# A graph network on one core: one-hot masks made in the max phases from a spread table instead of stored in the sum phase

## The chip, the core and the metric

One program runs on 1 core of one Trainium2 chip. The time is the device time of that core in microseconds. A core has TensorE (PE in the profile, its weight loads PEld), VectorE (DVE), ScalarE (ACT), GpSimd (POOL) and SyncE (SP), which run beside each other and wait for each other on semaphores, and DMA queues, which SP and POOL feed here.

## What is computed

Three layers over a graph of 12500 nodes with 96 features and 200000 edges sorted by destination; the reference, cut to its core:

```python
# phase 0: the message of an edge is an MLP of its 17 attributes times x[src]; segment SUM
h = relu(edge_attr @ W1.T + b1);  w = h @ W2.T + b2
agg = segment_sum(w * x[src], dst);  x = layernorm(x + relu(x @ Ws.T + bs + agg @ Wn.T + bn))
# phases 1 and 2: segment MAX of a table m
m = relu(h @ Wp + bp)
agg = segment_max(m[src], dst);  h = h @ Ws + agg @ Wn + b
# phase 1: h = l2norm(relu(h)); phase 2: h = l2norm(h); then x = layernorm(x + h)
```

## The kernel before, in words

The nodes are 98 blocks of 128, the edges 112 batches of 128 partitions x 14 tiles: partition p, tile t of a batch hold one edge. Every phase is 14 rounds J of 8 batches.

**Phase 0 (sum).** For each batch POOL issues 14 indirect gathers of rows of x into a ring of 8 slots (L1352), TensorE makes the edge weights (L1443, L1452), VectorE multiplies them onto the gathered rows (L2026), and TensorE adds the rows up with a one-hot matrix (L1463). Beside this, for every second batch d (56 of them, called dense) phase 0 prepares what the max phases need: a table `low` of 98 x 128 numbers, which says for each of 98 x 128 possible positions which row (0 none, 1 to 128) of a block of 128 nodes is looked up. The low table is stored (L1186), read back spread over all 128 partitions (`spread_low`, `low_bc`, 128x12544 bf16, 3136 KB, L1193), compared with the number of the partition in two halves on VectorE (`mask`, L2005), which gives the one-hot masks of the 98 blocks, and stored (`store_masks`, `a_tab`, 3136 KB, L1180).

**Phases 1 and 2 (max).** Of the 8 batches of a round, 4 (units u = 0 to 3) are gathered in POOL's way: 14 gathers each (L1372), a running max over the 14 tiles on VectorE (`steps`, L2179), and an extraction of the segments' ends by one-hot matmuls (L1563; the one-hots are one VectorE operation of 128x1792, L1914). The other 4 are dense: TensorE multiplies the table m, split into three bf16 parts (`m3_sb`), with the masks of all 4 at once (128x512), block by block. Two blocks make a cell: 6 matmuls (L1546) into one of three product banks; VectorE takes the max of each bank with `acc` (`cells`: first cell L2164, the others L2169). There are 49 cells a round, dealt out over 5 units of 3, 3, 2 and 2 cells with the steps of the gathered batches between. SP loads the masks in chunks of 5 blocks of 4 batches (640 KB, 20 chunks a round, five buffers). Edges that the masks can't hold (second edges to the same position) go through a small gather of their own: 12 gathers a round in unit 4 (`x_ring`, L1382), turned and scanned, extracted (L1608), and joined to the dense rows by `x_carry` (L1617 on TensorE and L2232 on VectorE, three times in turn).

**Order.** Each engine's program is written out by hand: the functions `body_sums` and `body_max` of each engine say what it does in a batch or a unit, in that order, and nothing is moved by a scheduler. POOL's gathers wait for `added_up` (phase 0), `extracted` (L1372) or `x_extracted` (L1382), that is for TensorE to be done with the ring slot. SP issues its DMAs in program order and waits before each for its own condition. Between two phases the node tables of the last round are finished (`tail`) before the gathers of the next phase may read the new m table (`m_tab`).

## Time and profile before

| | before |
|---|---|
| median of 3 runs | 5134.01 us (5127.31 to 5135.74) |
| profiled execution, and its span | 5136.71 us, 5134.9 us |
| busy | PE 4443.0 us (87%), DVE 3599.5 us (70%), POOL 3489.0 us (68%), PEld 66%, ACT 12% |
| granted TensorE clock, mean over the span | 0.783 |
| DMA | 1063.38 MB, mean 207 GB/s |

Phase 0 runs from the start to 2121.8 us (last gather) and a tail; phase 1 begins to gather at 2206 us, phase 2 at 3687 us. A busy time counts an instruction as long as it occupies its engine, also while it is held up inside by something else; "issue" before an instruction is time in which the engine waited for nothing that the profile shows.

### The profile page before, as it was taken

What the parts mean: (1) busy time and instruction counts of PE and PEld (TensorE: products, weight loads), DVE (VectorE), ACT (ScalarE), POOL (GpSimd) and SP (SyncE); (2) the same over time, 40 slices, a digit from 0 to 9 for tenths busy, and PEclk for the clock granted to TensorE, in tenths of its full rate; (3) what the DMA queues carried; (4) which work ended last, traced back from release to release, by engine and by line L of the source; (5) the groups of instructions that cost most, each with busy time, mean ns of one, the idle gap of its engine ahead of it and who ended that gap; (6) DMA issues with size and microseconds to landing.
All of it is one profiled execution on the core that took longest, in us unless ns stands there. A gap on an engine that the chain in (4) does not pass through costs nothing.

```text
span 5134.9 us, 80143 instructions
## 1 busy us (share of the span) xinstructions
PE 4443.0 (87%) x24436; PEld 3395.8 (66%) x24436; DVE 3599.5 (70%) x8328; ACT 607.8 (12%) x1592; POOL 3489.0 (68%) x3477
## 2 busy tenths in 40 slices
PE   6888888878888878579999999999799899899986
PEld 5777777767777767456666666666566666566654
DVE  6576666666666666457777777777577777777775
ACT  1111121111111111100001000100100000000000
POOL 7777777777777777467766666665277776666660
PEclk7555555655565555689999999999799999999997
DMA  5788787887887888876666666666576666666662
GB/s 161 213 249 246 231 255 229 250 252 217 259 240 234 259 226 239 246 246 194 189 194 194 178 185 196 192 177 191 175 198 187 186 193 192 184 176 198 185 182 84
DMA packets 725566, 1063.38 MB, mean 207 GB/s; under 512 B 322417, under 2 KB 620082, under 8 KB 710434
## 3 DMA queue, kind: packets, MB, share of 16 engines
q1 hardware_dynamic: 614338, 889.31, 53.5%
q0 software_dynamic: 110944, 170.63, 17.9%
q8 instruction: 136, 2.23, 0.2%
q14 instruction: 148, 1.21, 0.1%
HBM read 818.08 MB, written 241.51 MB: 206 GB/s over the span
## 4 chain that ended last, share of the span: by engine, by line
PE 43%; DVE 8%; issue 3%; DMA 1%; POOL 1%; ACT 1%; SPq 0%; DVEq 0%; ACTq 0%; POOLq 0%
PE b_ps L1546 30%; PE b_ps L1563 7%; PE b_ps L1608 2%; DVE b_acc L2169 1%; DVE b_x_run L2212 1%; PE b_ps L1427 1%; DVE b_ring L2179 1%; POOL b_ring L1372 1%; PE b_ps L1412 1%; PE b_ps L1553 1%; DMA b_a_sb<-b_a_tab 1%; PE b_ps L1617 1%; DVE b_x_keep L2237 0%; DVE b_node_new L2056 0%; DVE b_t L2099 0%
## 5 line engine op out<-in xcount | busy, mean ns | idle before, releaser
L1546 PE MATMUL b_ps<-b_a_sb,b_m_sb 128*96 128x512 bf16 x8232 | 1957.3, 393 | 117.6 <-DVE b_acc L2164 46.6
L1372 POOL DMA_INDIRECT b_ring<-b_m_tab,b_src_idx x1568 | 1527.7, 974 | 689.9 <-issue 545.8
L1352 POOL DMA_INDIRECT b_ring<-x_rows,b_src_idx x1563 | 1642.5, 1051 | 478.4 <-issue 476.1
L1546 PEld LDWEIGHTS b_ps<-b_a_sb,b_m_sb 128*96 128x96 bf16 x8232 | 1031.1, 128 | 861.0 <-issue 112.0
L2169 DVE TENSOR_TENSOR b_acc<-b_ps,b_acc 96x512 f32<-96x512 f32 x1316 | 901.8, 685 | 484.4 <-PE b_ps L1546 446.0
L1452 PE MATMUL b_ps<-b_w2a_sb,b_hT 97*128 97x96 f32 x3126 | 719.1, 401 | 318.9 <-DVE b_ring L2026 223.3
L1452 PEld LDWEIGHTS b_ps<-b_w2a_sb,b_hT 97*128 97x128 f32 x3126 | 649.6, 304 | 487.7 <-issue 224.4
L1463 PE MATMUL b_ps<-b_ring,b_hot 128*128 128x96 f32 x3126 | 687.6, 390 | 4.1 <-DVE b_ring L2026 4.0
L1463 PEld LDWEIGHTS b_ps<-b_ring,b_hot 128*128 128x128 f32 x3126 | 648.0, 302 | 4.5 <-DVE b_ring L2026 4.5
L1382 POOL DMA_INDIRECT b_x_ring<-b_m_tab,b_x_idx x336 | 317.6, 945 | 355.9 <-issue 255.7
L2179 DVE SCALAR_TENSOR_TENSOR b_ring<-b_ring,b_keep_b 128x96 f32<-128x96 f32 x1456 | 460.4, 316 | 48.8 <-DMA b_ring<-b_m_tab,b_src_idx 10.2
L1563 PEld LDWEIGHTS b_ps<-b_ring,b_hot 128*128 128x128 f32 x3136 | 360.6, 193 | 12.8 <-DVE b_hot L1914 3.0
L1563 PE MATMUL b_ps<-b_ring,b_hot 128*128 128x96 f32 x3136 | 367.4, 275 | 1.6 <-DVE b_hot L1914 1.6
L2005 DVE TENSOR_SCALAR b_a_new<-b_low_bc,b_low_row 128x6272 bf16<-128x6272 bf16 x112 | 208.5, 1863 | 194.5 <-DMA b_low_bc<-b_low_tab 192.9
L2026 DVE TENSOR_TENSOR b_ring<-b_ps,b_ring 128x384 f32<-128x384 f32 (+1 forms) x447 | 223.4, 500 | 155.3 <-DMA b_ring<-x_rows,b_src_idx 127.2
L1759 ACT ACTIVATE b_hT<-b_ps,b_b_sb 96x512 f32<-96x512 f32 (+1 forms) x447 | 244.8, 624 | 707.1 <-PE b_ps L1443 706.9
L1914 DVE TENSOR_TENSOR b_hot<-b_ps,b_end_rel 128x1792 f32<-128x1792 f32 x112 | 225.7, 2015 | 0.0
L1914 DVE TENSOR_TENSOR b_hot<-b_ps,b_rel 128x1792 f32<-128x1792 f32 x112 | 225.4, 2013 | 0.0
L1443 PE MATMUL b_ps<-b_ea_sb,b_w1r_sb 17*96 17x512 f32 (+1 forms) x894 | 200.1, 887 | 10.5 <-ACT b_m_sb L1744 9.8
L1964 DVE TENSOR_SCALAR b_hot_hi<-b_iota_b,b_hi_p,b_low_v 128x98 bf16<-128x98 bf16 x784 | 177.9, 334 | 0.0
L1805 ACT ACTIVATE b_held_in<-b_ps 128x96 f32<-128x96 f32 x112 | 28.0, 250 | 1260.5 <-PE b_ps L1569 1260.5
L1427 PE MATMUL b_ps<-b_wpsa_sb,b_nodeT 97*128 97x192 f32 x392 | 109.7, 447 | 34.6 <-ACT b_self_out L1750 18.6
(177 smaller groups left out, 3518.5 us busy)
## 6 DMA issues: line engine op xcount, KB each, us to landing
...
b_ea_sb<-b_ea SPq DMA_DIRECT2D x112, 256.0 KB
b_ring<-b_m_tab,b_src_idx POOLq DMA_INDIRECT x1568
b_ring<-x_rows,b_src_idx POOLq DMA_INDIRECT x1563
...
```

The costliest lines, as they stand in the source:

```text
L1352: pool.indirect_dma_start(ring[:, s, t, :], None, x_rows, bass.IndirectOffsetOnAxis(src_idx[:, s, t:t + 1], 0)).then_inc(gathered0[s][t // ...
L1372: pool.indirect_dma_start(ring[:, u, t, :], None, m_tab[ph - 1], bass.IndirectOffsetOnAxis(src_idx[:, u, t:t + 1], 0)).then_inc(gathered1[ ...
L1382: pool.indirect_dma_start(x_ring[:, t, :], None, m_tab[ph - 1], bass.IndirectOffsetOnAxis(x_idx[:, t:t + 1], 0)).then_inc(x_gathered, 16)
L1452: mm = nc.tensor.matmul(ps_w[g % 2][:, i * D:(i + 1) * D], hT[:, g, i * P:(i + 1) * P], w2a_sb[:, :], start=True, stop=True)
L1463: mm = nc.tensor.matmul(ps_sum[:, 0:D], hot[:, q, t, :], ring[:, s, t, :], start=t == 0, stop=is_int(b, 0) and t == b_steps(b) - 1)
L1546: mm = nc.tensor.matmul(ps_cell[cell_bank(cell)][0:D, :].rearrange("p (s n) -> p s n", s=ND), m3_sb[:, j, part3, :], a_sb[:, c % ABUF, :, ...
L1563: mm = nc.tensor.matmul(ps_agg[:, 0:D], hot[:, 0, t, :], ring[:, u, t, :], start=t == 0, stop=t == BG - 1)
L1759: nc.scalar.activation(hT[0:D, g, 0:cols], ps_h[g][0:D, 0:cols], ACT.Relu, bias=b1_sb[:, 0:1]).then_inc(h_copied, 1)
L1914: return v.tensor_tensor(to, ps_iota[:, 0:n].unsqueeze(1).to_broadcast([P, g, n]), at.unsqueeze(2).to_broadcast([P, g, n]), ALU.is_equal)
L2026: v.tensor_tensor(rows, ps_w[g % 2][:, 0:n * D], rows, ALU.mult).then_inc(msg_done, 1)
L2169: v.tensor_tensor(acc_end[:, :] if cell == CELLS - 1 else acc[:, :], of, acc[:, :], ALU.max).then_inc(cell_done, 1)
L2179: v.scalar_tensor_tensor(ring[:, u, t, :], ring[:, u, t - 1, :], keep_b[:, u % 2, t:t + 1], ring[:, u, t, :], ALU.mult, ALU.max).then_inc( ...
```

## The change

Phase 0 no longer makes masks. It stores a smaller `low` table of 49 x 128 numbers from 0 to 256 for each dense batch (one number for a pair of blocks), and the 56 spreads, the 112 mask operations and the 56 stores of masks are gone. In the max phases SP reads the table spread over 128 partitions in chunks of 4 cells for 4 batches (`load_low`, 128x4x512 bf16, 512 KB, 13 a round, the last of one cell; two buffers), and VectorE makes the masks of both blocks of each cell from it (`masks`: two TENSOR_SCALAR of 128x2048 a chunk, compared with p+1 and p+129), three chunks ahead of TensorE, after the last cell of a chunk. TensorE then waits for `near_made` and `far_made` in place of a DMA. A fourth product bank is used (`cell_bank`).

Moved or reshaped at the same time: the one-hots of a gathered batch are two VectorE operations of 128x896, after the steps of parts 1 and 2 (`end_hots`), not one at the unit's end; the tables of the small gathers are made inside unit 4 (`x_keeps`, `x_hots`), not after its last cell; the three bf16 parts of phase 1's new table are made a round later, in unit 1 (`splits(J - 2)`); `x_carry` is one step on each engine in place of three in turn; the one-hots of the max phases read iota from SBUF, not from PSUM; some small tables are bf16; the first parts of m3 are loaded during the last round of phase 0; and the loops of SP, ACT and TensorE over the rounds of the max phases are written out.

```diff
-CJ = 5
-CHUNKS = -(-NBLK // CJ)
-ABUF = 5
+CQ = 4
+CHUNKS = -(-CELLS // CQ)
+ABUF = 3
+LBUF = 2
...
 def cell_bank(cell):
-    return 1 if cell == CELLS - 1 else cell % 3
+    return 2 if cell == CELLS - 1 else cell % 4
...
-            def store_masks(d):
-                sp.wait_ge(a_made, d + 1)
-                sp.sem_inc(store_begun, 1)
-                sp.dma_start(a_tab[bass.ds(d, 1), :, :].rearrange("a p n -> (a p) n"), a_new[:, :]).then_inc(a_stored, 16)
...
-            def spread_low(d):
-                if not is_int(d, 0):
-                    sp.wait_ge(a_made, d)
-                sp.wait_ge(low_stored, d * 16 + 16)
-                sp.dma_start(low_bc[:, :], low_tab[bass.ds(d, 1), :].to_broadcast([P, NBLK * P])).then_inc(low_loaded, 16)
...
+            def load_low(g):
+                if g >= LBUF:
+                    sp.wait_ge(near_made, g - LBUF + 1)
+                    sp.wait_ge(far_made, g - LBUF + 1)
+                J, n, at = g // CHUNKS % BT, len(chunk_cells(g)) * P, chunk_cells(g)[0] * P
+                sp.dma_start(low_in[:, g % LBUF, :, 0:n],
+                             low_tab[J * ND:(J + 1) * ND, at:at + n].unsqueeze(0).to_broadcast([P, ND, n])).then_inc(low_loaded[g % LBUF], 16)
...
             def tail():
                 load_nodes(BNC - 1)
                 if ph == 0:
-                    store_masks(NX - 2)
-                    spread_low(NX - 1)
                     store_rows(BNB - 1, rows_out[:, 1, :])
...
-        def mask(d, h):
-            half = slice(h * CELLS * P, (h + 1) * CELLS * P)
...
-            last = v.tensor_scalar(a_new[:, half], low_bc[:, half], low_row[:, 0:1], None, ALU.is_equal)
...
+        def masks(g):
+            n = len(chunk_cells(g)) * P
+            dve.wait_ge(low_loaded[g % LBUF], 16 * (g // LBUF + 1))
+            if g >= ABUF:
+                dve.wait_ge(cell_ready, cells_through(g - ABUF))
+            v.tensor_scalar(a_sb[:, g % ABUF, 0, :, 0:n], low_in[:, g % LBUF, :, 0:n], near_row[:, 0:1], None, ALU.is_equal
+                            ).then_inc(near_made, 1)
+            v.tensor_scalar(a_sb[:, g % ABUF, 1, :, 0:n], low_in[:, g % LBUF, :, 0:n], far_row[:, 0:1], None, ALU.is_equal
+                            ).then_inc(far_made, 1)
...
             def x_carry(F):
-                for i in range(1, ND):
-                    dve.wait_ge(carry_made, F * (ND - 1) + (turn * (ND - 1) + i))
-                    v.tensor_tensor(rows_x[:, i, :], ps[i % 2][:, 0:D], rows_x[:, i, :], ALU.max).then_inc(rows_ready, 1)
+                dve.wait_ge(carry_made, F + (turn + 1))
+                v.tensor_tensor(flat(rows_x[:, 1:ND, :]), ps[0][:, 0:(ND - 1) * D], flat(rows_x[:, 1:ND, :]), ALU.max
+                                ).then_inc(rows_ready, ND - 1)
```

Where instructions stand. First SyncE's queue at the end of phase 0, in the tail, before the change (`b_rows_out` are the sums of the last batch, `b_agg` the sums of the last nodes):

```order
L1186 DMA b_low_tab<-b_low_sb 98x128
L1143 DMA b_xT_sb<-xT 96x896
L1147 DMA b_res_in<-x_pm 128x672
L1180 DMA b_a_tab<-b_a_new 128x12544
L1193 DMA b_low_bc<-b_low_tab 128x12544
L1130 TENSOR_LOAD bounds_i
L1130 ISA x2
L1135 ISA
L1135 DMA b_agg_tab<-b_rows_out 128x96
L1138 DMA b_agg<-b_agg_tab 128x7x96
```

The same place after the change:

```order
L1205 DMA b_low_tab<-b_low_sb 49x128
L1166 DMA b_xT_sb<-xT 96x896
L1170 DMA b_res_in<-x_pm 128x672
L1153 TENSOR_LOAD bounds_i
L1153 ISA x2
L1158 ISA
L1158 DMA b_agg_tab<-b_rows_out 128x96
L1161 DMA b_agg<-b_agg_tab 128x7x96
```

The two large transfers of masks that stood ahead of the last rows' store are gone. Second VectorE in one unit of a max phase (u = 2), before (L2169 cells, L2179 steps, L1914 the one-hots):

```order
L2169 TENSOR_TENSOR b_acc<-b_ps,b_acc 96x512 x3
L2179 SCALAR_TENSOR_TENSOR b_ring<-b_ring,b_keep_b 128x96 x4
L2169 TENSOR_TENSOR b_acc<-b_ps,b_acc 96x512 x2
L2179 SCALAR_TENSOR_TENSOR b_ring<-b_ring,b_keep_b 128x96 x4
L2169 TENSOR_TENSOR b_acc<-b_ps,b_acc 96x512 x2
L2179 SCALAR_TENSOR_TENSOR b_ring<-b_ring,b_keep_b 128x96 x2
L2205 TENSOR_TENSOR b_rows_out<-b_ps,b_head_add 128x96
L1914 TENSOR_TENSOR b_hot<-b_ps,b_end_rel 128x1792
```

The same stretch after (L2187 cells, L2200 steps, L2026 and L2028 the masks, L1936 the one-hots):

```order
L2187 TENSOR_TENSOR b_acc<-b_ps,b_acc 96x512
L2026 TENSOR_SCALAR b_a_sb<-b_low_in,b_near_row 128x2048
L2028 TENSOR_SCALAR b_a_sb<-b_low_in,b_far_row 128x2048
L2187 TENSOR_TENSOR b_acc<-b_ps,b_acc 96x512 x2
L2200 SCALAR_TENSOR_TENSOR b_ring<-b_ring,b_keep_b 128x96 x4
L1936 TENSOR_TENSOR b_hot<-b_iota,b_end_rel 128x896
L2187 TENSOR_TENSOR b_acc<-b_ps,b_acc 96x512 x2
L2026 TENSOR_SCALAR b_a_sb<-b_low_in,b_near_row 128x2048
L2028 TENSOR_SCALAR b_a_sb<-b_low_in,b_far_row 128x2048
L2200 SCALAR_TENSOR_TENSOR b_ring<-b_ring,b_keep_b 128x96 x4
L1936 TENSOR_TENSOR b_hot<-b_iota,b_end_rel 128x896
L2187 TENSOR_TENSOR b_acc<-b_ps,b_acc 96x512 x2
```

Between two cells of a chunk's border there now stand two masks, and the one-hots stand in the middle of the unit in halves.

## Rows read from the trace of the kernel before

**Rows 1.** The page, span in 40 slices: TensorE clock granted, tenths of full speed.
```profile
PEclk7555555655565555689999999999799999999997
```

**Rows 2.** The page, costliest groups: instruction | busy us, mean ns | idle us before, releaser.
```profile
L1546 PE MATMUL b_ps<-b_a_sb,b_m_sb 128*96 128x512 bf16 x8232 | 1957.3, 393 | 117.6 <-DVE b_acc L2164 46.6
L1372 POOL DMA_INDIRECT b_ring<-b_m_tab,b_src_idx x1568 | 1527.7, 974 | 689.9 <-issue 545.8
L1352 POOL DMA_INDIRECT b_ring<-x_rows,b_src_idx x1563 | 1642.5, 1051 | 478.4 <-issue 476.1
...
L2169 DVE TENSOR_TENSOR b_acc<-b_ps,b_acc 96x512 f32<-96x512 f32 x1316 | 901.8, 685 | 484.4 <-PE b_ps L1546 446.0
...
L2005 DVE TENSOR_SCALAR b_a_new<-b_low_bc,b_low_row 128x6272 bf16<-128x6272 bf16 x112 | 208.5, 1863 | 194.5 <-DMA b_low_bc<-b_low_tab 192.9
```

**Rows 3.** Windows: start and end, length, busy us (x) by engine, granted clock, DMA share, GB/s.
```profile
1100.00:1200.00 100.00, 92.23 (x462) 82.60 (x462) 62.16 (x157) 16.31 (x36) 77.50 (x74) 0.50 0.84 253
...
2723.20:3437.00 713.80, 670.21 (x3728) 458.82 (x3727) 542.42 (x1115) 64.83 (x210) 465.18 (x476) 0.95 0.68 189
4080.00:4884.90 804.90, 738.50 (x4088) 496.50 (x4088) 623.63 (x1466) 50.92 (x168) 543.15 (x563) 0.95 0.67 187
```

**Rows 4.** One line's instructions, L1352: shortest, median and longest ns, first and last start.
```profile
L1352 POOL DMA_INDIRECT b_ring<-x_rows,b_src_idx x1563: 940/944/3867, 4.2 to 2121.8; - x196
```

**Rows 5.** Timeline, two stretches of phase 0: start us, us, engine and instruction.
```profile
1496.87 1.94 POOL L1352 DMA_INDIRECT b_ring<-x_rows,b_src_idx  x1 [0.30 <-issue]
...
1499.12 2.42 POOL L1352 DMA_INDIRECT b_ring<-x_rows,b_src_idx  x1 [0.30 <-issue]
...
1533.12 2.10 POOL L1352 DMA_INDIRECT b_ring<-x_rows,b_src_idx  x1 [0.30 <-issue]
...
1533.25 1.85 DVE L2005 TENSOR_SCALAR b_a_new<-b_low_bc,b_low_row 128x6272 bf16<-128x6272 bf16 x1 [2.00 <-DMA b_low_bc<-b_low_tab]
...
1535.53 2.42 POOL L1352 DMA_INDIRECT b_ring<-x_rows,b_src_idx  x1 [0.30 <-issue]
```

**Rows 6.** Timeline of phase 1, a shorter TENSOR_SCALAR between gathers.
```profile
2902.89 0.98 POOL L1372 DMA_INDIRECT b_ring<-b_m_tab,b_src_idx  x1 [0.30 <-issue]
2903.25 0.51 DVE L2079 TENSOR_SCALAR b_t<-b_t 128x672 f32<-128x672 f32 x1
...
2904.18 1.29 POOL L1372 DMA_INDIRECT b_ring<-b_m_tab,b_src_idx  x1 [0.30 <-issue]
```

**Rows 7.** Timeline from phase 0 to phase 1; SPq rows are when SyncE issues a DMA.
```profile
2138.22 3.62 DVE L2005 TENSOR_SCALAR b_a_new<-b_low_bc,b_low_row 128x6272 bf16<-128x6272 bf16 x2 [5.97 <-DMA b_low_bc<-b_low_tab]
...
2145.30 0.33 SPq L1160 DMA_DIRECT2D b_m_tab<-b_m_out  x1
...
2148.95 0.36 SPq L1180 DMA_DIRECT2D b_a_tab<-b_a_new  x1
...
2156.95 0.36 SPq L1135 DMA_DIRECT2D b_agg_tab<-b_rows_out  x1
2174.30 3.62 DVE L2005 TENSOR_SCALAR b_a_new<-b_low_bc,b_low_row 128x6272 bf16<-128x6272 bf16 x2 [28.96 <-DMA b_low_bc<-b_low_tab]
2174.47 0.38 SPq L1138 DMA_DIRECT2D b_agg<-b_agg_tab  x1
...
2177.96 1.70 PE L1405 MATMUL b_ps<-b_ident,b_agg 128*96 128x128 f32 x7 [44.13 <-DMA b_agg<-b_agg_tab]
```

**Rows 8.** Waits over 8 rounds of phase 2: engine, line <- releaser: total us, times, longest.
```profile
POOL b_ring L1372 <- issue: 133.3, 436, 0.5
...
POOL b_x_ring L1382 <- PE b_ps L1608: 85.6, 7, 14.1
...
PE b_ps L1546 <- DVE b_acc L2164: 29.9, 8, 3.7
...
PE b_ps L1546 <- DVE b_acc_end L2169: 19.8, 8, 2.5
```

253 lines of the change are left out of this document (135 added, 118 removed).

## The prediction

> **What bounds the kernel now.** I read the page first, then phase by phase, since the three phases have different limits: phase 0 takes 2122 us, the two max phases with their tails the other 3013 us.
>
> Phase 0. The costliest groups [rows 2] give POOL's gathers L1352 1642.5 us busy and 476.1 us idle before them, all of it "issue": time in which nothing was waited for. The view of that one line [rows 4] puts the last gather at 2121.8 us, and 1642.5 + 476.1 = 2118.6 is that whole stretch. POOL never waits for anybody, so its gathers set phase 0's length: 2121.8 / 112 = 18.94 us a batch. They are slower than they need be: the median gather takes 0.944 us [rows 4], the mean 1.051 [rows 2]. The timeline shows where the difference is [rows 5]: gathers beside a mask operation of VectorE take 1.94, 2.42, 2.10 and 2.42 us. VectorE's own idle time before its masks (192.9 us for `low_bc`) [rows 2] costs nothing here. TensorE is the next limit: 92.23 us busy in 100 at a granted clock of 0.50 [rows 3], that is at the lower of its two levels (1.2 GHz); all through phase 0 the slices show 0.5 to 0.7 [rows 1].
>
> Max phases. The windows of 7 and 8 whole rounds [rows 3] give rounds of 713.8 / 7 = 102.0 us in phase 1 and 804.9 / 8 = 100.6 us in phase 2. TensorE is busy 95.7 and 92.3 us of them, VectorE 77.5 and 78.0. TensorE sets the pace with small holes: of 8.3 us idle in a phase 2 round, 29.9 / 8 = 3.7 come at the first cell, which waits for VectorE and its bank, and 19.8 / 8 = 2.5 at the last [rows 8]. POOL is busy 543.15 / 8 = 67.9 us, and between gathers stands an issue gap of 133.3 / 436 = 0.306 us; it also waits 85.6 / 8 = 10.7 us a round for L1608 [rows 8]. So three engines are near 100 us, and what the change puts on VectorE has to be counted against all three.
>
> **Phase 0: the masks go.** 112 operations and 112 transfers are removed. What remains of a gather's time when its mask is gone is the excess over 0.944: 1.00, 1.48, 1.16 and 1.48, mean 1.28 us [rows 5]. 108 of the 112 masks stand beside gathers (the last two batches' stand in the tail [rows 7]): 108 x 1.28 = 138 us. The upper bound is the whole excess of the line, 1642.5 - 1563 x 0.944 = 167 us, the lower that of the two shortest, 108 x 1.0 = 108. I take 138: the sampled pairs are what a typical mask does. POOL's pace is then 18.94 - 138/112 = 17.7 us a batch. TensorE at its lower clock needs 0.9223 x 18.94 = 17.5 us, so it is now 0.2 us away from being the limit; I take off 5 us for places where it is. The ring of 8 slots lets POOL run ahead, and the smaller low table (49 wide one-hots for 98) shortens VectorE's work, which isn't on the path.
>
> **The tail of phase 0.** SyncE's queue had two 3136 KB transfers ahead of the last rows' store. In the trace [rows 7] VectorE waits 5.97 us and spends 3.62 on two masks ahead of the node work that ends in the store at 2145.30; without them that store goes at 2145.3 - 9.6 = 2135.7. From there the small DMAs took 3.65 us to 2148.95; the rows' store follows at once, at 2139.4, not at 2156.95. The load of `b_agg` waited until 2174.47, behind the mask transfers; no row shows how long it takes without them. I take 2 us for the store to land (1 to 6), and then the 3.5 us from the load to TensorE: 2144.9 in place of 2177.96, a gain of 33 us (28 to 34). Nothing else on this chain changes.
>
> **Start of phase 1.** TensorE no longer waits for chunks of 640 KB, the first parts of m3 come earlier, and the tails have a shorter `x_carry`. For this I take 6 us together, an estimate without a row of its own, between 0 and 20.
>
> **Max rounds: 26 masks on VectorE.** No row has the operation at 2048 elements. The pair of 128x6272 without gathers took 3.62 us [rows 7], 1.81 each. With about 0.14 of that as fixed, it streams at 1.67 us for 6272, so 2048 elements take 0.68 us and the small ones of 512 elements 0.28. 24 x 0.68 + 2 x 0.28 = 16.9 us a round. Splitting the one-hots in two adds another fixed part for each of 4, some 0.6. VectorE then has 78.0 + 17.5 = 95.5 us of work in a round: no longer hidden as a matter of course, but below 100.6.
>
> The same operations hold POOL up. In phase 0 a mask of 1.85 us cost a gather 1.28 us, 0.69 of its length. Then 16.9 x 0.69 = 11.7 us a round. POOL's work without them is 68 gathers x (0.944 + 0.306) = 85.0, and with the excess it has today (67.9 - 563/8 x 0.944 = 1.5) 86.5: it comes to 98.2 us. Bounds: a TENSOR_SCALAR of 0.51 us beside a gather of 0.98 [rows 6] speaks for as little as 0.04 a mask, 87.5 us a round; a pair in a row that each time costs the larger sampled excess, 13 x 1.48 = 19.2, gives 105.7. I take 98.2, since the form is that of phase 0 and not of the short float32 operation.
>
> TensorE keeps its 92.3 and 95.7 us. The fourth bank and the one-hots moved away from the unit's end shorten its holes at the first and last cell (6.2 us a round). With work of 95.5, 98.2 and 92.3 us on three engines that wait for each other I put 0.8 on the largest: rounds of 99.0 in phase 2, 1.6 less than now. In phase 1, where TensorE has 3.4 us more, I take 100.3, 1.7 less. For the 26 rounds outside the two first ones: 26 x 1.65 = 43 us. SyncE moves 512 KB x 13 in place of 640 KB x 20 a round; at a DMA share of 0.67 [rows 3] neither is a limit.
>
> Who waits for whom is seen in one pair: the mask that starts at 1533.25, after its gather began at 1533.12, still takes 1.85 us, and the gather grows to 2.10 [rows 5]. VectorE is not held up. So I add no waiting to VectorE's 95.5; were it held up for half a gather each time, that is the second half of rival 4, with 5150. A rule of the Trainium skill, page "SBUF — State Buffer", section "Who interferes with whom", says that VectorE's two-port modes and GpSimd share a port pair, that whoever issues first holds it for the whole instruction, and that the other fully blocks: by it masks would also wait for gathers. The row at 1533.25 agrees with a lock, but not with the order of waiting.
>
> **Sum.** 5136.7 (the profiled execution) - 133 (138 less 5) - 33 - 6 - 43 = 4921.7. The profiled execution lies 2.7 us above the median, 5134.0; taking that off, 4919, which I round to **4920**.
>
> **The rivals.**
> 1. *TensorE takes over phase 0.* For it: 92% busy at clock 0.50, all through the phase. If it keeps even half of today's idle time, it needs (92.23 + 3.9)% of 18.94 = 18.2 us a batch, and the gain is 112 x 0.74 = 83 us in place of 133: **4970**. Against it: slices with 0.6 and 0.7 [rows 1], which would leave room.
> 2. *The max rounds get longer.* VectorE and POOL, now loaded to 95 and 98 us, hold each other and TensorE up more than the 0.8 us that I allow: rounds of about 104, between my sum and POOL's upper bound of 105.7. 28 rounds x 4.3 us more: **5040**.
> 3. *POOL is barely held up.* With the 87.5 us of the lower bound, VectorE (95.5) and TensorE (95.7 in phase 1) set the rounds at about 96: 28 x 3.6 less, **4820**.
> 4. *Slower.* The masks are not so fast in their new shape, or wait for gathers. The float32 operation of 672 elements in 0.51 us [rows 6] is a rate at which 2048 elements would take about 1.2 us: 24 x 1.2 + 2 x 0.4 = 29.6 on VectorE, 108.2 us of work, rounds of about 109.5, so 28 x 9.8 = 274 us more: **5190**. If each mask waited for half a gather of 0.944, 26 x 0.47 = 12.3 would be added to the 95.5, and rounds of 108 give 5150. It decides from rounds that are (5134 - 4920)/28 = 7.6 us longer than I forecast, about 107. Against both: the masks of phase 0 are fast in the same bf16 form, and the row at 1533.25.
>
> **Chances.** Forecast 0.55, with 4865 to 4965 as its own range (terms at 108 and 167 in phase 0, POOL's share a few us a round either way); rival 1 0.13, rival 2 0.15, rival 3 0.08, rival 4 0.09. The range for 8 in 10 runs from 4835 to 5045: it leaves out rival 4 and the ends of rivals 2 and 3. A measurement of this kernel tells about 0.2% from no change, 10 us. Only rival 4, and the far end of rival 2, reaches there or beyond: faster 0.90, same 0.02, slower 0.08.
>
> **What would show it.** Phase 0: the gathers of x have a mean near their median of 0.944 and the last starts at about 1985 us; if at 2035, with semaphore waits in place of pure issue, it is rival 1. Tail: about 23 us from the last gather to TensorE's first turn of `b_agg`, now 56. Rounds: the first cell's copy every 99 to 100 us; the mask operations at 0.68 us, the gathers at 1.1 in the mean. If the mask rows show 1.2 us, rival 4 holds; if the gathers stay at 0.97 and rounds are at 96, rival 3. The prediction would be wrong above all if the price of a mask to POOL, measured on operations of 1.85 us, doesn't scale with their length.

## The result: 0.5% faster, not 4%

The changed kernel takes 5104.19 us (median of 20 runs, 5080.27 to 5140.25), the kernel before 5134.26 (20 runs, 5127.31 to 5148.07). The ratio is 0.9946, with a 95% interval of 0.993 to 0.9963. I had forecast 4920 with a range from 4835 to 5045: the sign is right, the size is a seventh of it. The scatter is new as well: 60 us between the runs of the changed kernel, 21 before. The profiled execution takes 5089.39 us, with a span of 5087.4, near the lower end of its runs.

The page of the changed kernel (granted clock in tenths over 40 slices, then the groups that answer to [rows 2]):

```profile
PEclk9555556555555656799999999999799999999997
...
L1392 POOL DMA_INDIRECT b_ring<-b_m_tab,b_src_idx x1568 | 1886.2, 1203 | 656.2 <-issue 565.8
L1568 PE MATMUL b_ps<-b_a_sb,b_m_sb 128*96 128x512 bf16 x8232 | 1923.0, 386 | 167.7 <-DVE b_acc L2187 89.6
L1372 POOL DMA_INDIRECT b_ring<-x_rows,b_src_idx x1563 | 1500.0, 960 | 509.4 <-issue 478.3
...
L2187 DVE TENSOR_TENSOR b_acc<-b_ps,b_acc 96x512 f32<-96x512 f32 x1316 | 899.2, 683 | 167.8 <-PE b_ps L1568 110.8
...
L2026 DVE TENSOR_SCALAR b_a_sb<-b_low_in,b_near_row 128x2048 bf16<-128x2048 bf16 (+1 forms) x364 | 261.2, 718 | 16.8 <-DMA b_low_in<-b_low_tab 16.8
```

The gathers of x (L1372) are down to a mean of 0.960 us from 1.051, as forecast. The gathers of m (L1392) went from 0.974 to 1.203. The masks (L2026, and L2028 with 716 ns) take 0.72 us in the mean of both shapes, where my sum has 16.9 / 26 = 0.65; those of 128x2048 alone take 0.75, where I had 0.68.

Windows, to be read against [rows 3]: a stretch of phase 0, 11 whole rounds of phase 1, 8 whole rounds of phase 2 (both from the copy of a first cell to another one):

```profile
1100.00:1200.00 100.00, 90.12 (x474) 80.07 (x476) 56.48 (x160) 18.70 (x44) 75.85 (x80) 0.55 0.54 69
2312.30:3459.20 1146.90, 1045.01 (x5853) 708.63 (x5852) 1012.34 (x2057) 101.55 (x330) 913.64 (x766) 0.96 0.54 121
4034.80:4840.60 805.80, 732.02 (x4090) 487.86 (x4089) 740.72 (x1690) 52.74 (x168) 639.63 (x546) 0.97 0.53 119
```

Rounds are 1146.9 / 11 = 104.3 us in phase 1 (before 102.0, forecast 100.3) and 805.8 / 8 = 100.7 in phase 2 (before 100.6, forecast 99.0). The line of the gathers of x, to be read against [rows 4] (durations in ns, first and last start; then what ended POOL's idle time, with us and times):

```profile
L1372 POOL DMA_INDIRECT b_ring<-x_rows,b_src_idx x1563: 941/947/2327, 4.3 to 2010.4; - x196
...
  issue: 478.3, 1548
  PE b_ps L1487: 23.3, 11
```

The last gather stands at 2010.4 us in place of 2121.8, and for the first time POOL waits for TensorE (L1487, the adding up). The timeline from phase 0 to phase 1 (SPq rows are SyncE issuing a DMA):

```profile
2047.83 0.33 SPq L1186 DMA_DIRECT2D b_m_tab<-b_m_out  x1
...
2052.22 0.38 SPq L1158 DMA_DIRECT2D b_agg_tab<-b_rows_out  x1
2068.38 0.38 SPq L1161 DMA_DIRECT2D b_agg<-b_agg_tab  x1
...
2071.73 1.70 PE L1425 MATMUL b_ps<-b_ident,b_agg 128*96 128x128 f32 x7 [26.29 <-DMA b_agg<-b_agg_tab]
...
2100.01 0.94 POOL L1392 DMA_INDIRECT b_ring<-b_m_tab,b_src_idx  x1 [88.67 <-issue]
```

The rows' store is issued at 2052.22, but the load behind it only at 2068.38, though no transfer of masks is in the queue any more.

**Where the 167 us went** (5089.4 in the profiled execution against the sum of 4921.7):

| stretch | before | after | forecast | miss |
|---|---|---|---|---|
| start to last gather of x | 2121.8 | 2010.4 | 1988.8 | 21.6 |
| last gather of x to first gather of m | 84.6 | 89.6 | 51.6 | 38.0 |
| first gather of m to the end | 2928.5 | 2987.4 | 2879.5 | 107.9 |

The first gather of m stands at 2206.40 before and at 2100.01 after. The last gather of x is not the end of phase 0. TensorE's last adding up stands behind it (the line's first and last start, before and after):

```profile
L1467 PE MATMUL b_ps<-b_rows_out,b_hot_carry x222: 275/421/422, 68.3 to 2133.1; 128*128 128x96 f32 x111
L1487 PE MATMUL b_ps<-b_rows_out,b_hot_carry x222: 275/421/421, 73.9 to 2044.8; 128*128 128x96 f32 x111
```

It follows the last gather by 11.3 us before and by 34.4 after: POOL runs ahead, and TensorE doesn't follow at its pace. Taken there, phase 0 got 88.3 us shorter (forecast 133, a miss of 44.7), and the way from there to the first gather of m fell from 73.3 to 55.2, that is by 18.1 (forecast 33, a miss of 14.9). Together these are the first two lines of the table.

Of the last line I had forecast a gain of 49 (43 and 6), and it got 58.9 longer. By the first cell's copies: from the first gather of m to the third copy 1.1 us more, the next 11 rounds of phase 1 24.5 more, the last copy of phase 1 to the first of phase 2 159.1 against 147.8, the two rounds behind it 106.8 and 107.5 against 91.7 and 99.7 (22.9 more), the next 11 rounds 2.4 more, the end 3.6 less.

### The profile page after: what moved, and what is told of

It reads as the page before. It is cut to its first block, busy times and chain, and to the rows that moved or that the text cites. A ratio compares the mean times of both kernels' runs of the same rounds, so it can differ in the third digit from the quotient of the medians.

```text
span 5087.4 us, 77868 instructions
## 1 busy us (share of the span) xinstructions
PE 4449.5 (87%) x24436; PEld 3379.5 (66%) x24436; DVE 3800.6 (75%) x9001; ACT 610.6 (12%) x1592; POOL 3759.0 (74%) x3477
## 3 DMA queue, kind: packets, MB, share of 16 engines
q0 software_dynamic: 110944, 170.63, 23.3%
## 4 chain that ended last, share of the span: by engine, by line
POOL 23%; PE 17%; issue 9%; DVE 7%; DMA 2%; ACT 1%; SPq 0%; POOLq 0%; DVEq 0%
POOL b_ring L1392 20%; PE b_ps L1568 10%; POOL b_x_ring L1402 3%; PE b_ps L1585 3%; DVE b_acc L2187 1%; DVE b_ring L2200 1%; DVE b_hot L1936 1%; DMA b_agg<-b_agg_tab 1%; PE b_ps L1447 1%; DVE b_a_sb L2028 1%; PE b_ps L1630 1%; DVE b_a_sb L2026 1%; PE b_ps L1432 1%; PE b_ps L1425 0%; PE b_ps L1440 0%
## 5 line engine op out<-in xcount | busy, mean ns | idle before, releaser
L1392 POOL DMA_INDIRECT b_ring<-b_m_tab,b_src_idx x1568 | 1886.2, 1203 | 656.2 <-issue 565.8
L1568 PE MATMUL b_ps<-b_a_sb,b_m_sb 128*96 128x512 bf16 x8232 | 1923.0, 386 | 167.7 <-DVE b_acc L2187 89.6
L1372 POOL DMA_INDIRECT b_ring<-x_rows,b_src_idx x1563 | 1500.0, 960 | 509.4 <-issue 478.3
L1568 PEld LDWEIGHTS b_ps<-b_a_sb,b_m_sb 128*96 128x96 bf16 x8232 | 1003.7, 125 | 889.2 <-DVE b_acc L2187 128.9
L2187 DVE TENSOR_TENSOR b_acc<-b_ps,b_acc 96x512 f32<-96x512 f32 x1316 | 899.2, 683 | 167.8 <-PE b_ps L1568 110.8
L1483 PE MATMUL b_ps<-b_ring,b_hot 128*128 128x96 f32 x3126 | 691.7, 391 | 2.1 <-issue 1.1
L1483 PEld LDWEIGHTS b_ps<-b_ring,b_hot 128*128 128x128 f32 x3126 | 651.6, 304 | 3.1 <-issue 1.7
L2200 DVE SCALAR_TENSOR_TENSOR b_ring<-b_ring,b_keep_b 128x96 f32<-128x96 f32 x1456 | 461.5, 317 | 87.9 <-DMA b_ring<-b_m_tab,b_src_idx 49.4
L1402 POOL DMA_INDIRECT b_x_ring<-b_m_tab,b_x_idx x336 | 371.5, 1106 | 102.5 <-issue 102.5
L1585 PE MATMUL b_ps<-b_ring,b_hot 128*128 128x96 f32 x3136 | 384.4, 282 | 0.1
L1585 PEld LDWEIGHTS b_ps<-b_ring,b_hot 128*128 128x128 f32 x3136 | 372.4, 198 | 10.9 <-issue 0.3
L2026 DVE TENSOR_SCALAR b_a_sb<-b_low_in,b_near_row 128x2048 bf16<-128x2048 bf16 (+1 forms) x364 | 261.2, 718 | 16.8 <-DMA b_low_in<-b_low_tab 16.8
L2028 DVE TENSOR_SCALAR b_a_sb<-b_low_in,b_far_row 128x2048 bf16<-128x2048 bf16 (+1 forms) x364 | 260.5, 716 | 0.0
L1936 DVE TENSOR_TENSOR b_hot<-b_iota,b_end_rel 128x896 f32<-128x896 f32 x224 | 243.1, 1085 | 0.0
L1936 DVE TENSOR_TENSOR b_hot<-b_ps,b_rel 128x1792 f32<-128x1792 f32 x112 | 225.5, 2013 | 0.1
```

The source lines that it names most:

```text
L1372: pool.indirect_dma_start(ring[:, s, t, :], None, x_rows, bass.IndirectOffsetOnAxis(src_idx[:, s, t:t + 1], 0)).then_inc(gathered0[s][t // ...
L1392: pool.indirect_dma_start(ring[:, u, t, :], None, m_tab[ph - 1], bass.IndirectOffsetOnAxis(src_idx[:, u, t:t + 1], 0)).then_inc(gathered1[ ...
L1402: pool.indirect_dma_start(x_ring[:, t, :], None, m_tab[ph - 1], bass.IndirectOffsetOnAxis(x_idx[:, t:t + 1], 0)).then_inc(x_gathered, 16)
L1483: mm = nc.tensor.matmul(ps_sum[:, 0:D], hot[:, q, t, :], ring[:, s, t, :], start=t == 0, stop=is_int(b, 0) and t == b_steps(b) - 1)
L1568: mm = nc.tensor.matmul(ps_cell[cell_bank(cell)][0:D, :].rearrange("p (s n) -> p s n", s=ND), m3_sb[:, j, part3, :], a_sb[:, g % ABUF, h, ...
L1585: mm = nc.tensor.matmul(ps_agg[:, 0:D], hot[:, 0, t, :], ring[:, u, t, :], start=t == 0, stop=t == BG - 1)
```

## The experiments

The theories. **A**: the masks hold up POOL's gathers more than I allowed, and POOL sets the rounds. **B**: the rounds are set by TensorE and VectorE waiting for each other in the new order, not by POOL. For the smaller misses: TensorE paces phase 0; something other than the mask transfers delays the last rows' store. All ratios are against the kernel before, on the same chip; rounds are read from one profiled execution each, and e1, e2 and e4 ran on one chip, e5 to e8 on a second, e9 to e12 on a third, e13 to e15 on a fourth.

### e1: no masks to speak of in the max phases

```diff
-            n = len(chunk_cells(g)) * P
+            n = len(chunk_cells(g)) * P if g < ABUF else 1
```

> The changed kernel with the mask operations of the max phases cut from 128x2048 to 128x4 after the first three chunks (so TensorE multiplies with stale masks: wrong numbers, same work); loads, waits and order are kept. Theory A (the masks hold up POOL's gathers, and POOL, at 68 gathers x 1.25 us plus 16 to 18 us of hold-up, sets the rounds of 101 to 104 us): the mean of the gathers of m returns from 1.20 to about 0.97 us and the rounds fall to TensorE's 92 to 96 us plus a few us of holes, 95 to 98; time about 28 x 5 = 140 us less than the changed kernel, 4960. Rival B (the rounds are long because of the new order on VectorE and the holes it leaves on TensorE, 9 us a round): the rounds stay at 100 or above although the gathers are quick, and the time stays above 5070.

4885.51 us, ratio 0.9515 (0.948 to 0.9551). Six rounds of each max phase:

```profile
2683.00:3284.00 601.00, 563.74 (x3196) 389.08 (x3195) 478.68 (x1122) 55.28 (x180) 409.28 (x412) 0.97 0.55 125
3907.20:4467.30 560.10, 533.83 (x3067) 365.09 (x3066) 481.17 (x1268) 39.03 (x126) 429.67 (x429) 0.98 0.58 130
```

Phase 1 has 100.2 us a round, phase 2 93.4. So the 26 masks cost 7.3 us a round in phase 2 and 4.1 in phase 1. What I hadn't expected is the level they start from: without masks phase 2 is 7 us a round quicker than before the change, where I had credited everything but the masks with some 1.6. It doesn't separate A from B: with the operations go both POOL's hold-up and VectorE's own time. e6 separates them.

### e6: fewer gathers, everything else the same

```diff
-                    for t in range(BG):
+                    for t in range(BG - 1):
```

> The changed kernel with 13 instead of 14 gathers in each gathered batch of the max phases (the last tile keeps old rows; the work on all other engines is the same): 4 of 68 gathers a round less. Theory A (POOL sets the rounds): each round is 4 x 1.25 us plus about 1 us of hold-up shorter, some 5 to 6 us, as far as the next limit (about 96) allows: phase 2 rounds of 95 to 97 in place of 101, time 5104 - 28 x 5 = about 4965. Rival B (VectorE's order or TensorE's holes set them): no change beyond 1 us a round, time within 30 us of 5104.

5053.67 us, ratio 0.9853 (0.9827 to 0.9879): 50 us less than the changed kernel, neither 140 nor nothing. Of the 44 us between the profiled executions, 26 lie in phase 0, where the instructions are the same (last gather of x at 1984.4, and at 2010.4 in the changed kernel), so only 18 are the rounds'. Five rounds of phase 1 and six of phase 2:

```profile
2809.60:3338.50 528.90, 485.90 (x2661) 330.43 (x2660) 460.00 (x936) 46.06 (x150) 377.25 (x321) 0.94 0.50 116
4202.30:4799.00 596.70, 545.09 (x3068) 366.07 (x3067) 555.67 (x1268) 39.67 (x126) 474.20 (x403) 0.97 0.52 120
```

Phase 1 is at 105.8 us a round, not shorter at all, and POOL has slack (377.25 us busy and 320 gaps of 0.305 make 475 of 528.9): B holds there. Phase 2 is at 596.7 / 6 = 99.5, 1.3 less than after the change. POOL was the limit (A) by these 1.3 us and no more: here it makes 403 gathers in 6 rounds that need 384, so it gets ahead and no longer sets them. The 6 us that are left above e1's 93.4 are the masks' time in the order of VectorE and TensorE (B), though VectorE is busy only 555.67 / 6 = 92.6 us a round.

In the changed kernel's phase 2 POOL is busy 639.63 / 8 = 80.0 us and has 68 gaps of 0.305, 100.7 in all, which is the round, and makes 546 gathers where 8 rounds need 544. In its phase 1 POOL is as full (83.1 us busy and 69.6 gaps of 0.305 make 104.3), but it makes 766 gathers where 11 rounds need 748. An engine without idle time that gets ahead of its consumers isn't what sets the rounds.

### e7: three banks

```diff
-    return 2 if cell == CELLS - 1 else cell % 4
+    return 1 if cell == CELLS - 1 else cell % 3
```

> The changed kernel with three product banks as before the change. With POOL as the limit (theory A) the fourth bank is worth nothing or little: within 0.5 us a round, time 5095 to 5125. If the bank was what kept TensorE running while two masks stand on VectorE (theory B: the coupling of TensorE and VectorE sets the rounds), rounds are 2 to 4 us longer and the time 5160 to 5220.

5099.57 us, ratio 0.9955 (0.9916 to 0.9994), inside the changed kernel's own scatter. Seven rounds of phase 1 and eight of phase 2:

```profile
2728.80:3468.80 740.00, 659.55 (x3726) 446.15 (x3725) 645.09 (x1310) 64.50 (x210) 589.46 (x495) 0.97 0.53 119
4038.90:4849.50 810.60, 724.21 (x4089) 483.25 (x4088) 742.59 (x1690) 51.12 (x168) 642.37 (x553) 0.97 0.52 119
```

The rounds are 105.7 and 101.3 us, against 104.3 and 100.7. The whole time hides this, since the last gather of x came at 1992.4, 18 us earlier than in the changed kernel's profile. In phase 1 rounds with four banks reach 105.8 too (e6), so what the fourth bank gains beside the masks is some 0.6 us a round in phase 2, and in phase 1 nothing that these runs can tell.

### e5: the kernel before with tiny masks in phase 0

```diff
-            half = slice(h * CELLS * P, (h + 1) * CELLS * P)
+            half = slice(h * CELLS * P, (h + 1) * CELLS * P if is_int(d, 0) else h * CELLS * P + 64)
```

> The kernel before, with the two mask operations of each dense batch but the first cut from 128x6272 to 128x64 (stale masks after that); the two transfers of 3136 KB for each batch and everything else are kept. Theory A (only VectorE's operation holds up the gathers in phase 0): the gathers' mean falls from 1.051 to about 0.96 us, the last gather of phase 0 comes at about 2010 us as in the changed kernel, and the time is about 110 us less than before, 5024. If the transfers hold up gathers too, the gathers stay at 0.98 or more. If TensorE paces phase 0 once POOL is freed, POOL shows 20 to 30 us of waits for the adding up, as in the changed kernel; if not, the last gather comes at about 1985. The tail from the last gather to the next phase's first one should be about as long as in the changed kernel plus the two mask transfers.

5016.41 us, ratio 0.9768 (0.9718 to 0.9818). Its gathers of x:

```profile
L1352 POOL DMA_INDIRECT b_ring<-x_rows,b_src_idx x1563: 940/945/2423, 4.3 to 1989.7; - x196
...
  issue: 480.9, 1555
...
  PE b_ps L1467: 1.5, 5
```

The last gather is at 1989.7, 132 us earlier, although all 112 transfers of 3136 KB are still made: VectorE's operation alone had held POOL up, and 138 was about the right price for POOL. POOL waits 1.5 us for TensorE here; in the changed kernel it waits 23.3. But TensorE's last adding up (L1467) stands at 2038.7, 49 us behind the last gather and only 94 earlier than in the kernel before: what POOL gains here doesn't all reach the next phase.

### e2: the tail's order

```diff
-                else:
+                elif not (last and k == K - 1):
                     if not is_int(d, 0):
                         store_places(d - 1, (k // 2 - 1) % 2)
...
             def tail():
+                if ph == 0:
+                    store_rows(BNB - 1, rows_out[:, 1, :])
                 load_nodes(BNC - 1)
                 if ph == 0:
-                    store_rows(BNB - 1, rows_out[:, 1, :])
+                    pass
...
                 load_sums(BNC - 1)
                 if ph == 0:
+                    store_places(NX - 2, (NX - 2) % 2)
+                    store_low(NX - 1)
                     store_places(NX - 1, (NX - 1) % 2)
```

> The changed kernel with the last small stores of phase 0 (places and low table of the last two dense batches) issued behind the load of the last sums, and the last rows' store first in the tail. Theory A (the last rows' store needs 16 us to land because stores in pieces of 2 bytes and others stand ahead of it on the same DMA engines): the load of the last sums is issued 2 to 4 us after the rows' store and the first gather of phase 1 comes 12 us earlier relative to the last gather of phase 0 (now 89.6 us behind it, then about 77). Rival B (the rows' store itself is slow, or lands late for another reason): the 16 us stay. The whole time is 0 to 15 us less, hard to tell from the scatter of the kernel.

5080.51 us, ratio 0.9896 (0.9854 to 0.9938). The timeline:

```profile
2048.87 0.35 SPq L1158 DMA_DIRECT2D b_agg_tab<-b_rows_out  x1
...
2050.49 0.38 SPq L1161 DMA_DIRECT2D b_agg<-b_agg_tab  x1
...
2061.03 1.70 PE L1429 MATMUL b_ps<-b_ident,b_agg 128*96 128x128 f32 x7 [14.53 <-DMA b_agg<-b_agg_tab]
...
2089.46 0.94 POOL L1396 DMA_INDIRECT b_ring<-b_m_tab,b_src_idx  x1 [78.67 <-issue]
```

From the rows' store to the load behind it are now 1.62 us, not 16.16. It is 14.7 to 15.2 in the five other runs that keep the order of the change, and 1.6 in all seven with this one: what stood ahead of the store was the delay. The edit takes two things from there, the small stores and the two loads for the last nodes (`b_xT_sb` and `b_res_in`, 336 KB each), and no run separates them. In the trace of the changed kernel it is packets of these two loads that are still under way from 2052 to 2066 us, most at 0.5 to 1.4 us each where they take 0.13 to 0.2 in e2. So the loads are slow behind the small stores, as far as the order of the packets tells, and the rows' store stands behind both.

Some of the gain is given back, since the load of the sums now takes 10.5 us to TensorE (3.4 in the changed kernel) with those stores beside it. From TensorE's last adding up (2045.9) to the first gather of m are 43.6 us, 11.6 less than in the changed kernel. With the old order this is 53.8 to 55.2 in six executions, with the new one 37.4 to 43.6 in seven.

### e4: the far masks on ScalarE

```diff
-            v.tensor_scalar(a_sb[:, g % ABUF, 1, :, 0:n], low_in[:, g % LBUF, :, 0:n], far_row[:, 0:1], None, ALU.is_equal
-                            ).then_inc(far_made, 1)
...
+                nc.scalar.activation(of, low_in[:, g % LBUF, :, 0:n], ACT.Square, bias=minus_far[:, 0:1]).then_inc(far_half, 1)
+                act.wait_ge(far_half, g + 1)
+                nc.scalar.activation(of, of, ACT.Relu, bias=ones[:, 0:1], scale=-1.0).then_inc(far_made, 1)
```

> The changed kernel with the far half of the masks made on ScalarE in two passes, square(x - (p+129)) and relu(1 - that); the near half stays on VectorE. Theory A (POOL, held up by the masks, sets the rounds): the hold-up of 16 us a round is about halved, rounds of 95 to 98 us in phase 2 and 97 to 100 in phase 1, time 5104 - 28 x 4.5 = about 4980. Rival B (the order on VectorE and TensorE sets them): rounds stay within 1 us of 101 and 104. Rival C (ScalarE's passes delay its small copies, which TensorE and VectorE wait for): rounds longer than now.

5842.45 us, ratio 1.1395 (1.1373 to 1.1416). A miss for all three theories in size:

```profile
L1846 ACT ACTIVATE b_a_sb<-b_low_in,b_minus_far 128x2048 bf16<-128x2048 bf16 (+1 forms) x364 | 689.3, 1894 | 55.0 <-DMA b_low_in<-b_low_tab 45.2
```

One pass takes 1.9 us, so a far mask takes 3.8 against VectorE's 0.75, and 13 of them stand in bursts between ScalarE's small copies. Rounds of 128 to 135 us came of it, with TensorE waiting for ScalarE and POOL for an index load behind SyncE's waits. It says nothing on POOL's hold-up.

### e8: a version that beats both

```diff
+            def store_masks(g):
...
+                sp.dma_start(a_tab[g, :, :, :, 0:n], a_sb[:, g % ABUF, :, :, 0:n]).then_inc(a_stored[g % ABUF], 16)
+            def load_masks(g):
...
+                sp.dma_start(a_sb[:, g % ABUF, :, :, 0:n], a_tab[f, :, :, :, 0:n]).then_inc(a_loaded[g % ABUF], 16)
```

> A version meant to be better: the changed kernel with the tail order of e2_tail_order, and with phase 1's masks, once made on VectorE, stored by chunks of 1 MB; phase 2 loads them instead of making them. Phase 2 then has no mask operations beside its gathers: its rounds should fall from 101 to the 93 us of e1_tiny_masks, 14 x 8 = 112 us less; phase 1 keeps its 104 us if the stores (1 MB in 8 us) land beside its work. Sum from 5080: about 4970. If the loads or stores cost as much in DMA or in SyncE's order as the masks did on VectorE, the time stays at 5050 or more.

4978.89 us (4960.52 to 5006.92), ratio 0.9712 (0.9667 to 0.9757): as expected, and the quickest complete kernel of this study (e1, which is quicker, leaves the masks out). Eleven rounds of phase 1 and ten of phase 2:

```profile
2309.70:3479.30 1169.60, 1057.64 (x5853) 719.97 (x5852) 1013.20 (x2058) 101.34 (x330) 930.30 (x786) 0.95 0.80 239
3820.20:4745.90 925.70, 886.55 (x5103) 609.18 (x5102) 769.15 (x1852) 65.13 (x210) 705.98 (x722) 0.98 0.64 201
```

Phase 2 has 92.6 us a round at a granted clock of 0.98, phase 1 106.3 at 0.95. This phase 2 loads its masks as the kernel before did, and takes 8 us less than it. The next runs ask why.

### e9 to e12: which move gained those 8 us

Each undoes one move in e8: three banks (as e7's diff), the one-hots whole at the unit's end, the tables of the small gathers at the round's end, x_carry in three turns:

```diff
(e10)
-                    end_hots(J, u, b, 0)
-                    end_hots(J, u, b, 1)
+                    one_hots(hot[:, 0], tiles_of(end_rel, b), iota1).then_inc(hot_ready, 1)
(e11, behind sum_up)
+                if u == U:
+                    x_keeps(J)
+                    x_hots(J)
(e12, VectorE)
-                dve.wait_ge(carry_made, F + (turn + 1))
-                v.tensor_tensor(flat(rows_x[:, 1:ND, :]), ps[0][:, 0:(ND - 1) * D], flat(rows_x[:, 1:ND, :]), ALU.max
-                                ).then_inc(rows_ready, ND - 1)
+                for i in range(1, ND):
+                    dve.wait_ge(carry_made, F * (ND - 1) + (turn * (ND - 1) + i))
+                    v.tensor_tensor(rows_x[:, i, :], ps[i % 2][:, 0:D], rows_x[:, i, :], ALU.max).then_inc(rows_ready, 1)
```

> e8_masks_kept, whose phase 2 loads its masks as the kernel before did but takes 92.4 us a round where before took 100.5, with three product banks in place of four. What it tells: which of the moves that came with the change gained those 8 us, of which I had credited 1.6. Theory A (the one-hots in the middle of the unit free TensorE's first cell): phase 2 rounds stay within 0.7 us of 92.4. Theory B (the bank): 95 or more. Time 4979 or 4979 + 14 x 3 = 5020.

> e8_masks_kept with the one-hots of a gathered batch as one operation of 128x1792 at the end of the unit, as before the change. Theory A (that this operation stands between the unit's last cell and the next one's first and lets TensorE's banks fill): phase 2 rounds of 95 to 98 us, TensorE's idle time up by 3 us or more; time 4979 + 28 x 3 = about 5060. If it is something else, 92 to 93.

> e8_masks_kept with the tables of the small gathers made after the last cell of the round again, as before the change: about 5 us of VectorE work that the next round's first cell waits behind. Theory A (this is the larger part of the 3.7 us that TensorE waited for the first cell before): phase 2 rounds of 95 to 97, with TensorE's wait on the first cell's copy back; time 4979 + 28 x 3 = about 5060. If not, 92 to 93.

> e8_masks_kept with x_carry in three turns of TensorE and VectorE again. Before the change TensorE waited 13.9 us in 8 rounds there. Theory: phase 2 rounds of 94 to 95 us, time 4979 + 28 x 2 = about 5035; if the waits are absorbed elsewhere, 92 to 93.

Ten rounds of phase 2 in each took 954.9, 925.3, 946.1 and 990.0 us, against e8's 925.7. So the bank is worth 2.9 us a round there (with no masks on VectorE), the one-hots nothing, the tables 2.0, and x_carry 6.4. That is not what I expected: the one-hots were to gain 3 us or more, x_carry 2. The parts make 11.3 us where e8 gains 8.0 on the kernel before, so they overlap and can't be added up. The window of e12:

```profile
3961.90:4951.90 990.00, 917.87 (x5113) 621.55 (x5112) 774.18 (x1872) 64.47 (x210) 697.30 (x721) 0.95 0.61 188
```

TensorE is busy 91.8 us a round in place of 88.7, at a clock of 0.95 in place of 0.98, for the same work. The whole times, 5083.57 (ratio 0.9894), 5056.33 (0.9838), 5070.06 (0.9872) and 5222.37 (1.019), can't be set against e8's: on that chip phase 0, with the same instructions, ended at 2076.2, 2075.8, 2076.5 and 2051.7 us, and at 2011.8 in e8. Only e12 stands clear of it: its phase 1 took 114.0 us a round (1254.2 / 11), and it is 166 us slower than e10 on the same chip.

### e14 and e15: x_carry alone, in both kernels

The first is the kernel before with the single step (e12's diff turned round, and its counterpart on TensorE), the second the changed kernel with three turns.

> The kernel before with one piece of the change only: x_carry as one step on TensorE and one on VectorE. e12_kept_carry_in_turn lost 6 us a round in phase 2 and 8 in phase 1 by undoing it. Theory A (this piece alone gains, whatever stands around it): rounds of 94 to 96 us in phase 2 where before took 100.5, the granted clock of TensorE up from 0.95 to 0.97 or 0.98, time 5134 - 27 x 5 = about 5000: faster than the whole change. Theory B (it needs the other moves, since in the kernel before the one-hots at the unit's end and the tables come next to it): rounds of 98 to 100, time 5090 to 5125.

> The changed kernel with x_carry in three turns again, so the change without that piece. If e12's loss carries over: rounds 4 to 8 us longer, time 5104 + 28 x 6 = about 5270, slower than the kernel before by 2 to 3%. If POOL's limit of 100.7 us hides it in phase 2, only phase 1 is longer: 5104 + 13 x 8 = about 5200.

e14: 5011.48 us, ratio 0.9763 (0.9747 to 0.9779). e15: 5314.85 us, ratio 1.0354 (1.0337 to 1.0371). Seven rounds of phase 1 and eight of phase 2 in e14, eight of phase 2 in e15:

```profile
2702.80:3386.30 683.50, 651.48 (x3731) 450.61 (x3728) 540.19 (x1101) 65.02 (x210) 460.88 (x475) 0.98 0.68 196
4006.50:4769.90 763.40, 712.20 (x4088) 484.10 (x4088) 621.44 (x1450) 51.86 (x168) 551.69 (x572) 0.98 0.69 197
```

```profile
4183.10:5045.00 861.90, 755.74 (x4095) 501.46 (x4094) 745.21 (x1706) 52.73 (x168) 658.57 (x572) 0.93 0.49 113
```

With this one piece the kernel before has rounds of 97.6 and 95.4 us, and is 93 us quicker than the whole change; the change without it is 3.5% slower than before, with 107.7 us a round in phase 2. The trace of the kernel before shows the mechanism. Its x_carry, round 24 (timeline, TensorE):

```profile
4598.09 0.36 PE L1617 MATMUL b_ps<-b_rows_x,b_hot_carry_x 128*128 128x96 f32 x2
...
4599.84 0.30 PEld L1617 LDWEIGHTS b_ps<-b_rows_x,b_hot_carry_x 128*128 128x128 f32 x2 [1.55 <-DVE b_rows_x L2232]
...
4600.65 0.47 PEld L1617 LDWEIGHTS b_ps<-b_rows_x,b_hot_carry_x 128*128 128x128 f32 x2 [0.52 <-DVE b_rows_x L2232]
...
4601.71 0.48 PE L1621 MATMUL b_ps<-b_hot_carry_x,b_rows_x 128*96 128x1 f32 x2 [0.35 <-DVE b_rows_x L2232]
```

The same stretch in windows of 3 us (the column behind POOL's is the granted clock):

```profile
4597.40:4600.40 3.00, 1.51 (x8) 0.92 (x6) 2.31 (x7) 0.00 (x0) 2.09 (x4) 1.00 0.38 64
4600.40:4603.40 3.00, 2.40 (x8) 1.72 (x9) 2.20 (x3) 0.27 (x1) 2.39 (x3) 0.55 0.79 256
4603.40:4606.40 3.00, 3.00 (x8) 1.42 (x7) 1.32 (x5) 0.00 (x0) 2.16 (x3) 0.50 0.28 49
4606.40:4609.40 3.00, 3.00 (x15) 1.84 (x14) 0.97 (x2) 0.00 (x0) 2.32 (x3) 0.81 0.38 52
```

TensorE is busy 1.51 us of 3 while it and VectorE take turns; in the next windows its clock is 0.55 and 0.50, the lower level, and matmuls of cells go at half speed until some 8 us later. With the single step, the same place in e14:

```profile
4591.30:4594.30 3.00, 3.00 (x21) 2.21 (x20) 1.52 (x5) 0.00 (x0) 0.92 (x1) 1.00 0.55 195
4594.30:4597.30 3.00, 3.00 (x20) 2.21 (x19) 2.86 (x7) 0.27 (x1) 2.08 (x4) 1.00 0.35 62
4597.30:4600.30 3.00, 3.00 (x17) 1.84 (x16) 2.90 (x6) 0.00 (x0) 2.39 (x3) 1.00 0.77 257
```

The clock stays at full speed. The turns cost TensorE about 2 us of waiting and about 3 us of work at the lower clock. The whole windows of phase 2 say the same: for the same matmuls TensorE is busy 738.50 / 8 = 92.3 us a round before [rows 3] and 712.20 / 8 = 89.0 in e14, and idle 8.3 and 6.4.

### e13: no waits for the small stores in phase 0

```diff
-                    act.wait_ge(x_stored, d * 48 - 48)
+                    act.wait_ge(xidx_ready, d - 1)
...
-                dve.wait_ge(x_stored, d * 48 - 48)
+                dve.wait_ge(x_stored, d * 48 - 96)
```

> e8_masks_kept with four buffers for the new places in phase 0 in place of two, and with ScalarE waiting for VectorE's read of its table instead of for the stores to DRAM. Theory A (VectorE and ScalarE wait for the stores of places, which go in pieces of 2 bytes, and TensorE and then POOL wait behind them): POOL's waits for the adding up in phase 0 fall below 15 us and the last gather comes at 1980 to 1995 us; whole time 4979 less 15 to 30 on a chip where e8 has its 2012, so 4950 to 4965. Theory B (TensorE at its lower clock is itself the limit there): POOL's waits stay at 20 to 70 us, and the time within 15 us of 4979 or as the chip has it.

4990.84 us, ratio 0.973 (0.9714 to 0.9747), the last gather of x at 2003.4 and 17.8 us of waits for TensorE. Against e8's 2011.8 and 36.1 and, on the same chip as e13, e15's 2018.3 and 35.5 that is less; but without this edit e6 ended at 1984.4 with 8.6. One execution decides nothing here.

## Why the prediction was wrong, step by step

**Phase 0: masks at 1.28 us each, right for POOL; "I take off 5 us" for TensorE, wrong.** e5 gives 132 us for the masks on POOL where I had 133. The changed kernel's gathers got 111 of it, and its TensorE, whose last adding up is what the tail waits for, 88. The term of 5 us for TensorE as the next limit should have been about 50 (138 less 88). That is my first rival, which had 83 for the gain; I missed it since I looked for it at the last gather (2035), where the ring of 8 slots hides it. In the twelve other runs whose phase 0 is that of the changed kernel, or nearly so, the last gather came at 1984 to 2076 us, and later the more POOL waited for TensorE, but for small steps: 8.6 us of such waits in e6 (1984.4), 12.0 in e7 (1992.4), 36.1 in e8 (2011.8), 47.9 in e12 (2051.7), 68.3 in e9 (2076.2). What makes TensorE late in some of them stays open; I tried the waits for small stores (e13) without a verdict.

**Tail: 33 us, wrong.** From TensorE's last adding up it gained 18. The failed step is "I take 2 us for the store to land (1 to 6)". It landed after 16 us, about as long as before (17.5), because of what stood ahead of it in the queue, the small stores of places and of the low table with two loads of node inputs behind them (e2: 1.62 us with all of them moved behind). I had put [rows 7]'s wait down to the transfers of masks that stood next to it.

**Masks on VectorE: price a tenth too low, hold-up of POOL too small.** A mask of 128x2048 takes 0.75 us where I had 0.68, and one of 128x512 0.35 where I had 0.28. I had put the fixed part of an operation at 0.14, for which no row stood; e5's masks of 128x64 take 0.23 and those of 128x6272 1.85, which makes it 0.22. A pair of them beside a gather, in the timeline of phase 2:

```profile
4662.10 2.02 POOL L1392 DMA_INDIRECT b_ring<-b_m_tab,b_src_idx  x1 [0.30 <-issue]
4662.60 0.74 DVE L2026 TENSOR_SCALAR b_a_sb<-b_low_in,b_near_row 128x2048 bf16<-128x2048 bf16 x1
4663.26 0.74 DVE L2028 TENSOR_SCALAR b_a_sb<-b_low_in,b_far_row 128x2048 bf16<-128x2048 bf16 x1
...
4664.43 0.94 POOL L1392 DMA_INDIRECT b_ring<-b_m_tab,b_src_idx  x1 [0.30 <-issue]
```

The gather takes 2.02, 1.08 above its shortest, for two masks of 0.74. In whole: POOL is busy 80.0 us a round less 68 x 0.944 = 64.2, that is 15.8, less today's 1.5 for other things, 14.3, where I had 11.7. The masks are longer than I put them (26 x 0.717 = 18.6 us a round, not 16.9), which makes 1.2 of it; the share of their length that they cost POOL is 0.77 in place of 0.69, which makes the rest. Of the round's length this decides little: with POOL relieved (e6) phase 2 still has 99.5.

**The rounds: "I put 0.8 on the largest", the step that failed.** It was wrong in both directions, and the two errors partly cancelled, which was luck. On the gain's side the prediction sets the bank and the one-hots against TensorE's idle time, has x_carry only in the tails and the tables nowhere, 1.6 us a round in all. x_carry alone gives 4.4 in phase 1 and 5.2 in phase 2 of the kernel before (e14), since it also takes away a stretch at the lower clock, and without masks phase 2 is 7.2 us a round quicker than before (e1). On the loss's side I took engines that wait for each other as if the fullest set the round, with 0.8 for the waiting. VectorE with 92.6 us of work and TensorE with 90.8 make a round of 99.5 even where POOL doesn't limit it (e6), 6 us more than without masks, and POOL's hold-up adds 1.3. In phase 1 the round is 104.3 with TensorE busy 95.0 and VectorE 92.0, and POOL's hold-up adds nothing that e6 can show. The waits of the 8 rounds of phase 2:

```profile
POOL b_ring L1392 <- issue: 137.2, 450, 0.3
...
PE b_ps L1568 <- DVE b_acc_end L2187: 37.1, 8, 4.9
...
DVE b_acc L2187 <- PE b_ps L1568: 19.2, 35, 0.6
```

TensorE now waits 37.1 / 8 = 4.6 us a round for the last cell's max alone, behind what VectorE does first; in e1, with masks of next to no length, it is 3.5, and 2.5 before. In phase 1 POOL isn't the limit (e6), and rounds differ with the clock. Two rounds of the changed kernel:

```profile
2627.80:2734.80 107.00, 97.59 (x533) 66.20 (x532) 91.96 (x187) 9.23 (x30) 85.65 (x71) 0.93 0.54 118
2943.50:3046.10 102.60, 93.05 (x533) 63.07 (x532) 91.96 (x187) 9.23 (x30) 81.87 (x69) 0.98 0.55 122
```

107.0 us at 0.93 and 102.6 at 0.98, with VectorE's 92 us the same in both. TensorE's idle time is the same too (9.4 and 9.6), and its busy time differs by 4.5: the whole difference is work at the lower clock. Where it falls differs from round to round, which fits the scatter of 60 us; that it is the scatter's cause was not tried.

**Rivals.** Rivals 1 and 2 came true together, where the prediction has them as alternatives: TensorE limits phase 0 (a gain of 88, rival 1 had 83), and the max rounds got longer (rival 2, with rounds of 104.3 in phase 1 as it said and 100.7 in phase 2). Their prices, 50 and 120 us, and the tail's 15 make 5105; that this meets the 5104 so closely is luck, since rival 2's price is for 28 rounds of 104. Rival 4 was wrong on the masks' speed. Rival 3 was wrong on POOL, which is held up by more than I forecast.

**Start of phases.** The 6 us that I took for the start of phase 1 and the tails, without a row, came as little: 1.1 more from the first gather of m to the third copy, 3.6 less at the end. What I hadn't costed is the start of phase 2, where POOL has no lead. With masks beside the first gathers the first two full rounds take 23 us more than before. In e8, with no masks there, they don't (90.2 and 96.9 us), and with fewer gathers (e6) it is 11 us (100.1 and 102.8).
